# Experts' replies summed by identity matmuls, and the outer film in one run ahead of the convolution

## The chip, the core and the metric

The kernel runs on one core of a Trainium2 chip. The metric is the device time of one execution in microseconds, the median over several runs. Engines are named as in the profile: PE is TensorE's matmul row, PEld its weight loads, DVE is VectorE, ACT is ScalarE, POOL is GpSimd, SP is SyncE. TensorE's clock is granted at one of two levels, 1.2 and 2.4 GHz; the profile shows it as a share (0.50 or 1.00).

## The reference, cut to what matters

The program is a residual stream `x` of 2048 tokens (32 x 64) by 128 features in float32 that passes eight layers: `x = x + layer(layernorm(x))`. The change touches two of them.

The second attention layer (`_L1_xattn_ref`) modulates a convolution over the 64 positions (each of the 128 features has a kernel of its own) by a scale and a shift that come from the attention's context `c_t`:

```python
scale_out, shift_out = jnp.split(c_t @ W_film_out + b_film_out, 2, axis=-1)
y = s4d(x, ...)                       # a causal convolution per feature, as a 64x64 Toeplitz matrix
y = y * (1.0 + mod_gate * scale_out) + mod_gate * shift_out
xt = x_text + y
```

The layer behind it (`_L1_ffn_ref`) is a mixture of eight experts. Each token goes to its two best, and the answers are added:

```python
h = gelu(einsum('td,edf->tef', xf, w1) + b1, approximate=False)
y = einsum('tef,efd->ted', h, w2) + b2
out = einsum('ted,te->td', y, combine)     # combine: softmax over the two best gates, 0 elsewhere
```

`x + out` is then normalised again for the next layer, which needs the mean and variance of each token.

## The kernel before, in words

The stream lies in SBUF as `core.x` [128 partitions, NT = 16 tiles, D = 128]; a chunk is TC = 4 tiles, that is 128x512, and there are NC = 4 chunks. `core.mv` holds each token's mean and variance. The program is a chain of stages.
**The mix stage** (`stage_l1_mix`, L1525). TensorE computes the outer film, per tile one matmul of 128x256 in float32 (scale and shift side by side, `film_out`, L1543 to L1549), and the convolution, for each feature d and each half of the partitions one 64x64 Toeplitz matrix against 64x16 (`convolved`, L1551). A float32 matmul shows as two records in the trace. `p_film` has room for two chunks, so `film_out(c)` for c of 2 and 3 waits until DVE has read chunk c - 2 (`out_ready`). The convolution goes over four blocks of 32 features. The order on TensorE is: film chunks 0 and 1, block 0, film chunk 2, block 1, film chunk 3, blocks 2 and 3 (L1559 to L1566). Beside it ACT writes the normalised stream `z` (`l_text` in the trace), POOL adds an offset to it, and DVE takes scale (L1590) and shift (L1593) of each chunk out of PSUM. When all four chunks are there, DVE multiplies each finished block by the scale (L1598) and adds `z` (L1601). After the fourth block it computes the statistics of all sixteen tiles (L1604, L1608), and the stage ends.

**The experts' stage** (second half of `stage_l1_experts`, L1838, scratch names `l1gb_`). Tokens were scattered by POOL into 39 tiles of slots, one expert a tile. For each tile TensorE turns the tokens, multiplies by the first weights (L2100) and the second (L2109), ACT applies gelu between, DVE scales the answer by the token's gate (L2189), and POOL sends it to `moe_replies` in DRAM by an indirect DMA (L2054). Behind the 39 tiles TensorE turns three weight matrices of a later layer (L3240), and ACT copies them out (L3223). SP waits until all replies have been written, and then loads them in order (L2041): for each of the four chunks two DMAs of 256 KB, the reply of the best expert and that of the second. For each chunk DVE waits for both, adds them (L2196), adds the sum to the stream (L2198) and runs `TileStore`, a helper that computes bn_stats of four tiles (L341), bn_aggr (L346) and a copy of the moments into `core.mv` (L349), each step waiting for the one before it.

Of the kernel before, what the change touches and what calls it, by code (L numbers as in the profile page):

```python
# [10 lines left out]
ALU = mybir.AluOpType  # L11
# [3 lines left out]
P = 128  # L15
B, S, D, DC = 32, 64, 128, 96
N = B * S
NT = N // P
CH = 512
NC = N // CH  # L20
TC = CH // P
# [1503 lines left out]
def stage_l1_mix(core, film, toeplitz, text):  # L1525
# [4 lines left out]
    with Scratch(core, "l1m") as s:  # L1530
# [4 lines left out]
        p_y = s.ps("p_y", [P, D, NT])  # L1535
        p_film = s.ps("p_film", [P, 2, TC, 2 * D])
        minus_ready, film_done, out_ready, z_ready, z_offset, conv_done, scaled_ready, stored, stats_ready = s.sems_of(
            "minus_ready film_done out_ready z_ready z_offset conv_done scaled_ready stored stats_ready")

        with nc.Block() as block:  # L1540
            @block.tensor
            def _(pe):
                def film_out(c):  # L1543
                    if c >= 2:
                        pe.wait_ge(out_ready, 2 * (c - 1))
                    for i in range(TC):
                        t = c * TC + i
                        last = pe.matmul(p_film[:, c % 2, i, :], film.film_ctxT[:, t * P:(t + 1) * P],
                                         film.weights_out[:].rearrange("p n d -> p (n d)"), start=True, stop=True)  # L1549
                    last.then_inc(film_done, 1)  # L1550

                def convolved(b):
                    for d in range(b * BLOCK, (b + 1) * BLOCK):
                        for half in range(2):
                            rows = slice(half * S, (half + 1) * S)
                            last = pe.matmul(p_y[rows, d, :], toeplitz.matrix[rows, :, d], film.mod[rows, :, d], start=True, stop=True)
                    last.then_inc(conv_done, 1)

                film_out(0)  # L1559
                film_out(1)  # L1560
                for loaded in toeplitz.loaded:
                    pe.wait_ge(loaded, 16 * S // toeplitz.GROUPS)
                for b in range(NC):
                    convolved(b)
                    if b < 2:
                        film_out(b + 2)  # L1566

            @block.scalar
            def _(act):
# [268 lines left out]
def stage_l1_experts(core, moe, images):  # L1838
# [5 lines left out]
    E, K, J = 8, 4, moe.TILES  # L1844
# [4 lines left out]
    with ExitStack() as stack:  # L1849
# [6 lines left out]
        with Scratch(core, "l1ga") as s:  # L1856
# [6 lines left out]
            counts, tiles, ended = s.sb("counts", [P, P]), s.sb("tiles", [E, P]), s.sb("ended", [E, J])  # L1863
            p_x = [s.ps(f"p_x{a}", [P, TC, P]) for a in range(2)]
# [128 lines left out]
        with Scratch(core, "l1gb") as s:  # L1993
            inbox = s.sb("inbox", [P, J, moe.WIDTH])
            outbox = inbox[:, :, 0:D]
            replies = rows[:].rearrange("p t k w -> p (t k w)")[:, 0:2 * N].rearrange("p (k t d) -> p k t d", k=2, t=NT)
# [5 lines left out]
            p_x, p_y, p_h, p_g = ([s.ps(f"p_{n}{a}", [P, F]) for a in range(2)] for n in ("x", "y", "h", "g"))  # L2002
            p_c = p_x[0][0:E, :].rearrange("p (i n) -> p i n", n=P)
            p_b = p_y[0][:].rearrange("p (i d) -> p i d", d=D)
            bank = p_g[1]
            (scattered, x_turned, xT_ready, h_done, h_ready, g_ready, y_done, y_ready, returned, c_turned, combT_ready, b_done, b_read, summed,
             stored) = s.sems_of(
# [3 lines left out]
            inbox_loaded = [s.sem(f"inbox_loaded{n}") for n in range(batches)]  # L2011
            w1_loaded = [s.sem(f"w1_loaded{a}") for a in range(AHEAD)]
            replies_loaded = [s.sem(f"replies_loaded{c}") for c in range(NC)]
            store = TileStore(core, s, stored, tiles=TC)
            level3 = Fp4Weights(core, s, bank)
            images.scratch(s, inbox[:].rearrange("p j w -> p (j w)"), hidden_tiles[:].rearrange("p n f -> p (n f)"), (p_x[1], p_y[1]), p_g[0], moe.lower)
            with nc.Block() as block:
# [40 lines left out]
                def _(pe):  # L2058
# [66 lines left out]
                        down(j, e)  # L2125
                    for n, room in enumerate((p_h[0], p_h[1], p_g[0])):
                        level3.turn(pe, n, room)

                @block.scalar
                def _(act):  # L2130
                    def weights(c):
                        act.wait_ge(c_turned, c + 1)
                        act.copy(combT[:, c * TC:(c + 1) * TC, :], p_c[:]).then_inc(combT_ready, 1)

                    images.on_scalar(act, 0)
                    for c in range(NC):
                        weights(c)
                    images.on_scalar(act, 1)
                    for j in range(J):
                        act.wait_ge(h_ready, j + 1)  # L2140
                        if j >= 2:
                            act.wait_ge(y_done, j - 1)
                        act.activation(g[j % 2], h[j % 2], ACT.Gelu).then_inc(g_ready, 1)  # L2143
                    for n, room in enumerate((p_h[0], p_h[1], p_g[0])):
                        level3.keep(act, n, room)

                @block.vector
                def _(dve):
# [34 lines left out]
                    for j in range(J):  # L2183
# [5 lines left out]
                        dve.tensor_scalar(outbox[:, j, :], p_y[j % 2][:, 0:D], inbox[:, j, D + 1:D + 2], None, ALU.mult).then_inc(y_ready, 1)  # L2189
                        if j % 2 and j // 2 < level3.PIECES:  # L2190
                            level3.piece(dve, j // 2)
                    dve.wait_ge(b_read, NC)
                    for c in range(NC):
                        at = slice(c * TC, (c + 1) * TC)
                        dve.wait_ge(replies_loaded[c], 32)
                        dve.tensor_tensor(replies[:, 0, at, :], replies[:, 0, at, :], replies[:, 1, at, :], ALU.add).then_inc(summed, 1)  # L2196
                        dve.wait_ge(summed, c + 1)
                        store(dve, c, lambda out: dve.tensor_tensor(out, core.x[:, at, :], replies[:, 0, at, :], ALU.add))  # L2198

WEIGHTS = (("d2v", 96 * 128), ("img", 128 * 128), ("txt", 128 * 128), ("att0", 128 * 64), ("att1", 128 * 64),
# [1450 lines left out]
```

## Time and profile before

| | |
|---|---|
| time, median of 3 runs | 1134.46 us (1131.89 to 1135.89) |
| the profiled execution's own time | 1131.25 us |
| its span, first to last instruction | 1129.5 us |
| PE busy | 744.5 us (66%), 7859 instructions |
| DVE busy | 746.6 us (66%), 2335 instructions |
| ACT busy | 410.4 us (36%) |
| POOL busy | 377.2 us (33%) |
| mean granted TensorE clock | 0.752 |

Times in the views are microseconds from the start of the span. A line of the timeline is a run of like instructions of one engine: start, length, engine, line of the code, operation, output and inputs, and how many; in brackets the idle time of the engine before it and who ended it. A busy PE is a row of pipelined matmuls, so the length of one record is longer than the distance to the next. A line of the windows gives, for one stretch, the busy time of each engine and the count of its instructions, the granted clock, the share of DMA time and its rate. A DMA's landing time is counted from its issue.

### The profile page before, as it was taken

How to read it: one execution, taken by the hardware profiler on the slowest of the kernel's cores; microseconds unless marked ns; L12 is line 12 of the kernel's file. 1: busy time of each engine (PE TensorE's matmuls, PEld its weight loads, DVE VectorE, ACT ScalarE, POOL GpSimd, SP SyncE). 2: the span in 40 equal slices, each digit the busy share in tenths (PEclk: the TensorE clock that was granted, in tenths of full speed). 3: DMA queues.
4: the chain of work that ended last, by engine and by line, in shares of the span. 5: the costliest groups of instructions: out<-in, count | busy, mean ns of one | idle time of the engine just before them, and what ended most of it. 6: DMA issues, size and time to landing. Idle time of an engine off the chain costs nothing. (4 is left out here: it accounts for less than half of the span.)

```text
span 1129.5 us, 21570 instructions
## 1 busy us (share of the span) xinstructions
PE 744.5 (66%) x7859; PEld 549.2 (49%) x7859; DVE 746.6 (66%) x2335; ACT 410.4 (36%) x789; POOL 377.2 (33%) x470
## 2 busy tenths in 40 slices
PE   4887587566667866462899156449799999922322
PEld 2555344345445844431898045225687878611111
DVE  4898488699992346555787655665365656459985
ACT  3788522333322053321232322325344444332221
POOL 3563899233333040065344000010021212114544
PEclk9999799555556679555999658659799999965555
DMA  8400000011000050013543200000000000000000
GB/s 307 180 2 2 0 1 1 19 54 55 28 2 1 2 93 1 1 68 91 183 152 125 82 1 1 0 1 0 1 2 3 3 2 2 2 1 0 10 9 19
DMA packets 23418, 42.54 MB, mean 38 GB/s; under 512 B 2658, under 2 KB 13507, under 8 KB 22580
## 3 DMA queue, kind: packets, MB, share of 16 engines
q1 hardware_dynamic: 21044, 36.50, 9.7%
q0 software_dynamic: 2272, 4.69, 1.3%
q8 instruction: 63, 1.03, 0.4%
q14 instruction: 39, 0.32, 0.1%
HBM read 22.56 MB, written 8.40 MB: 27 GB/s over the span
## 5 line engine op out<-in xcount | busy, mean ns | idle before, releaser
L3040 POOL TENSOR_TENSOR l3x_probs<-l3x_E,l3x_inv 128x1024 f32<-128x1024 f32 x16 | 30.9, 1932 | 103.4 <-DVE l3x_inv L3079 103.4
L362 ACT ACT_TABLE_LOAD x9 | 11.5, 1283 | 140.9 <-PEq L151 140.9
L3065 DVE TENSOR_REDUCE l3x_top<-l3x_p_s 128x8 f32<-128x512 f32 x32 | 20.6, 687 | 59.5 <-PE l3x_p_s L2911 59.5
L2054 POOL DMA_INDIRECT moe_replies<-l1gb_inbox x39 | 37.9, 972 | 56.7 <-DVE l1gb_inbox L2189 51.8
L2143 ACT ACTIVATE l1gb_hidden<-l1gb_hidden 128x512 f32<-128x512 f32 x39 | 24.6, 630 | 75.0 <-DVE l1gb_hidden L2175 70.5
L2100 PE MATMUL l1gb_p_h<-l1gb_xT,l1gb_w_now 128*128 128x128 f32 x312 | 44.6, 288 | 6.6 <-issue 4.6
L680 POOL TENSOR_TENSOR l0x_kspread<-l0x_kT,l0x_groupmask 128x512 f32<-128x512 f32 x32 | 32.7, 1042 | 40.9 <-ACT l0x_kT L604 40.8
L963 PE MATMUL l0f_p_h<-l0f_hpad,l0f_taps 128*128 128x512 f32 x96 | 43.2, 596 | 3.4 <-DVE l0f_hpad L1025 3.4
L3402 PE MATMUL l3fb_p_h<-identity_bf,l3fb_hq 128*128 128x128 bf16 x64 | 8.3, 311 | 55.6 <-DVE l3fb_hq L3340 55.6
L2100 PEld LDWEIGHTS l1gb_p_h<-l1gb_xT,l1gb_w_now 128*128 128x128 f32 x312 | 39.5, 198 | 10.6 <-issue 8.8
L2109 PE MATMUL l1gb_p_y<-params_l1w,l1gb_hidden 128*128 x312 | 41.1, 275 | 0.8 <-ACT l1gb_hidden L2143 0.8
L3046 POOL TENSOR_TENSOR l3x_xb<-x,out_bias_l_bo 128x128 f32<-128x128 f32 x16 | 7.3, 455 | 98.5 <-DVE x L3096 98.5
L2175 DVE TENSOR_TENSOR l1gb_hidden<-l1gb_p_h,params_l1g 128x512 f32<-128x512 f32 x39 | 26.9, 689 | 19.3 <-issue 11.6
L2109 PEld LDWEIGHTS l1gb_p_y<-params_l1w,l1gb_hidden 128*128 128x128 f32 x312 | 37.9, 192 | 0.9 <-issue 0.9
L2050 POOL DMA_INDIRECT moe_slots<-l1g_rows,l1g_slot_of x32 | 34.8, 1088 | 10.0 <-issue 10.0
L1310 DVE MATCH_REPLACE8 l1a_left<-l1a_best,l1a_left 128x64 f32<-128x64 f32 x192 | 38.0, 209 | 0.0
L2891 PE MATMUL l3x_p_qk<-ctxT,params_l3x 96*128 96x128 f32 x256 | 33.7, 288 | 3.7 <-PEq L151 3.7
L3402 PEld LDWEIGHTS l3fb_p_h<-identity_bf,l3fb_hq 128*128 128x128 bf16 x64 | 6.2, 141 | 61.5 <-DVE l3fb_hq L3340 61.5
L3333 POOL TENSOR_TENSOR l3fb_h_a<-l3fb_h_a,l3fb_h_big 128x512 f32<-128x512 f32 x16 | 25.8, 1635 | 28.1 <-DVE l3fb_h_big L3327 28.1
L2900 PE MATMUL l3x_p_qk<-l3x_xnT,params_l3x 128*128 128x128 f32 x256 | 34.5, 291 | 0.6 <-ACT l3x_xnT L2984 0.6
L2891 PEld LDWEIGHTS l3x_p_qk<-ctxT,params_l3x 96*128 96x128 f32 x256 | 32.3, 205 | 3.9 <-issue 3.9
L2920 PE MATMUL l3x_p_o<-params_l3x,ctxT 96*64 96x512 f32 x128 | 32.4, 629 | 1.3 <-DVE l3x_oT L3091 1.3
(657 smaller groups left out, 2409.8 us busy)
## 6 DMA issues: line engine op xcount, KB each, us to landing
l1gb_w_now<-params_l1w SPq DMA_DIRECT2D x39, 256.0 KB, 2.5
params_l1w<-in_l1w SPq DMA_DIRECT2D x2, 2048.0 KB, 12.0
l_toeplitz<-s4d_lags SPq DMA_DIRECT2D x64, 64.0 KB
moe_slots<-l1f_blank SPq DMA_DIRECT2D x1, 2535.0 KB, 16.1
l1gb_inbox<-moe_slots SPq DMA_DIRECT2D x9, 260.0 KB, 5.3
params_l3x<-in_l3x SPq DMA_DIRECT2D x1, 2048.0 KB, 22.3
l1g_rows<-moe_replies SPq DMA_DIRECT2D x8, 256.0 KB, 5.1
params_l2x<-in_l2x SPq DMA_DIRECT2D x1, 1028.5 KB, 16.0
```

The costliest lines, as they stand in the source:

```text
L680: pool.tensor_tensor(kspread[:, b, :, :], wide(kT[:, b * S:(b + 1) * S].unsqueeze(1), [P, HG, S]), wide(groupmask[:].unsqueeze(2), [P, HG, ...
L963: last = pe.matmul(p_h[:, k, :].rearrange("p (b n) -> p b n", n=S), taps[:, 3 * k + side, :], hpad[:, k, :, side:side + S], start=(side == ...
L1310: last = dve.match_replace(left[:, h, :], best[:, r, h, :], src[:, h, :], TAKEN)
L2050: pool.indirect_dma_start(moe.slots[:, :], bass.IndirectOffsetOnAxis(slot_of[:, k, t:t + 1], 0), rows[:, t, k, :], None).then_inc(scattere ...
L2054: pool.indirect_dma_start(moe.replies[:, :], bass.IndirectOffsetOnAxis(inbox[:, j, D:D + 1].bitcast(I32), 0), outbox[:, j, :], None).then_ ...
L2100: last = pe.matmul(p_h[j % 2][:, k * P:(k + 1) * P], w1_now[j % AHEAD][:, k * P:(k + 1) * P], xT[j % 2][:], start=True, stop=True)
L2109: last = pe.matmul(p_y[j % 2][:, 0:D], g[j % 2][:, k * P:(k + 1) * P], w2[:, bass.ds(e * F + k * P, P)], start=(k == 0), stop=(k == K - 1))
L2175: dve.tensor_tensor(blocks(h[j % 2]), blocks(p_h[j % 2]), wide(w("b1")[:, bass.ds(e * K, K)].unsqueeze(2), [P, K, P]), ALU.add).then_inc(h ...
L2891: last = pe.matmul(p_qk[:, j, :], w("Wk", DC)[:, j * P:(j + 1) * P], core.ctxT[0:DC, t * P:(t + 1) * P], start=True, stop=True)
L2900: last = pe.matmul(p_qk[:, j, :], w("Wq")[:, j * P:(j + 1) * P], xnT[:], start=True, stop=True)
L2920: last = pe.matmul(p_o[a * S:(a + 1) * S, b, :, :], core.ctxT[0:DC, t * P + b * S:t * P + (b + 1) * S], wv[:, a, :], start=True, stop=True)
L3040: pool.tensor_tensor(Pn[:], E[:], wide(inv[:].rearrange("p a j -> p j a").unsqueeze(3), [P, J, 2, S]), ALU.mult)\
```

## The change

In the mix stage TensorE issues all four film chunks first and then the four blocks of the convolution. The wait of chunks 2 and 3 for DVE stays as it was.

In the experts' stage the sums move from DVE to TensorE. Four PSUM banks that the experts' loop used (`p_x`, `p_y`) become one accumulator for each chunk. Behind the weight transposes TensorE waits for the bias sums and for the last use of these banks, and multiplies each chunk of the stream by the identity into its bank. When a chunk's two replies are there, it adds both by two more identity matmuls. ACT copies the bank to `core.x`. DVE computes bn_stats of the chunk's four tiles after the copy, and bn_aggr straight into `core.mv`, one chunk late, so that the wait between the two steps lies behind the next chunk's bn_stats. `TileStore` is no longer used in this stage.

```diff
@@ stage_l1_mix, tensor @@
-                film_out(0)
-                film_out(1)
+                for c in range(NC):
+                    film_out(c)
                 for loaded in toeplitz.loaded:
                     pe.wait_ge(loaded, 16 * S // toeplitz.GROUPS)
                 for b in range(NC):
                     convolved(b)
-                    if b < 2:
-                        film_out(b + 2)
@@ stage_l1_experts @@
+            p_new = (p_x[0], p_x[1], p_y[0], p_y[1])
+            new_stats = s.sb("new_stats", [P, NT, 6])
+            x_kept, stats_ready = s.sem("x_kept"), s.sem("stats_ready")
...
-            store = TileStore(core, s, stored, tiles=TC)
@@ tensor @@
                     for n, room in enumerate((p_h[0], p_h[1], p_g[0])):
                         level3.turn(pe, n, room)
+                    pe.wait_ge(b_read, NC)
+                    pe.wait_ge(xT_ready, J)
+                    pe.wait_ge(y_ready, J)
+                    flat = lambda ap: ap.rearrange("p t d -> p (t d)")
+                    for c in range(NC):
+                        pe.matmul(p_new[c][:], core.ident[:], flat(core.x[:, c * TC:(c + 1) * TC, :]), start=True, stop=False)
+                    for c in range(NC):
+                        pe.wait_ge(replies_loaded[c], 32)
+                        for k in range(2):
+                            last = pe.matmul(p_new[c][:], core.ident[:], flat(replies[:, k, c * TC:(c + 1) * TC, :]), start=False, stop=(k == 1))
+                        last.then_inc(summed, 1)
@@ scalar @@
+                    for c in range(NC):
+                        act.wait_ge(summed, c + 1)
+                        act.copy(core.x[:, c * TC:(c + 1) * TC, :].rearrange("p t d -> p (t d)"), p_new[c][:]).then_inc(x_kept, 1)
@@ vector @@
-                    dve.wait_ge(b_read, NC)
+                    def moments(c):
+                        dve.wait_ge(stats_ready, c + 1)
+                        for t in range(c * TC, (c + 1) * TC):
+                            dve.bn_aggr(core.mv[:, t, :], new_stats[:, t, :])
+
                     for c in range(NC):
-                        at = slice(c * TC, (c + 1) * TC)
-                        dve.wait_ge(replies_loaded[c], 32)
-                        dve.tensor_tensor(replies[:, 0, at, :], replies[:, 0, at, :], replies[:, 1, at, :], ALU.add).then_inc(summed, 1)
-                        dve.wait_ge(summed, c + 1)
-                        store(dve, c, lambda out: dve.tensor_tensor(out, core.x[:, at, :], replies[:, 0, at, :], ALU.add))
+                        dve.wait_ge(x_kept, c + 1)
+                        for t in range(c * TC, (c + 1) * TC):
+                            last = dve.bn_stats(new_stats[:, t, :], core.x[:, t, :])
+                        last.then_inc(stats_ready, 1)
+                        if c:
+                            moments(c - 1)
+                    moments(NC - 1)
```

## Rows read from the trace of the kernel before

**Rows 1.** The chain of waits that ended last, shares of the span by engine.
```profile
DVE 9%; ACT 1%; issue 1%; PE 1%; POOL 0%; POOLq 0%; DVEq 0%
```

**Rows 2.** Timeline of the mix stage: start, length, engine, line, operation, count, idle before.
```profile
350.63 5.46 PE L1548 MATMUL l1m_p_film<-l_film_weights_out,l_film_ctxT 128*128 128x256 f32 x16 [3.32 <-PEq L151]
356.03 7.22 PE L1556 MATMUL l1m_p_y<-l_mod,l_toeplitz 64*64 64x16 f32 x128
356.74 0.68 DVE L1593 TENSOR_TENSOR l_text<-l_text,l1m_p_film 128x512 f32<-128x512 f32 x1
363.18 3.78 PE L1548 MATMUL l1m_p_film<-l_film_weights_out,l_film_ctxT 128*128 128x256 f32 x8
366.89 7.23 PE L1556 MATMUL l1m_p_y<-l_mod,l_toeplitz 64*64 64x16 f32 x128
...
377.76 14.27 PE L1556 MATMUL l1m_p_y<-l_mod,l_toeplitz 64*64 64x16 f32 x256
...
392.07 0.69 DVE L1598 TENSOR_TENSOR l1m_scaled<-l1m_p_y,l1m_scale_out 128x512 f32<-128x512 f32 x1 [5.62 <-PE l1m_p_y L1556]
```

**Rows 3.** Windows, mix stage: busy PE, PEld, DVE, ACT, POOL; PEclk, DMA share, GB/s.
```profile
353.00:354.00 1.00, 1.00 (x4) 0.82 (x3) 0.00 (x0) 1.00 (x4) 0.84 (x1) 0.50 0.00 0
355.00:356.00 1.00, 1.00 (x6) 0.62 (x4) 0.69 (x2) 1.00 (x4) 0.73 (x2) 1.00 0.00 0
...
363.20:366.90 3.70, 3.70 (x12) 2.51 (x10) 0.00 (x0) 0.00 (x0) 0.00 (x0) 0.50 0.00 0
...
385.00:392.10 7.10, 7.03 (x128) 6.92 (x126) 1.41 (x3) 0.00 (x0) 0.00 (x0) 0.50 0.01 2
```

**Rows 4.** Timeline in stretches of a tenth, for the starts of single film records.
```profile
355.29 0.59 PE L1548 MATMUL l1m_p_film<-l_film_weights_out,l_film_ctxT 128*128 128x256 f32 x2
...
355.72 0.38 PE L1548 MATMUL l1m_p_film<-l_film_weights_out,l_film_ctxT 128*128 128x256 f32 x1
```

**Rows 5.** Timeline of the experts' tail: the last expert, and first and last chunk of replies.
```profile
621.33 0.35 DVE L2189 TENSOR_SCALAR l1gb_inbox<-l1gb_p_y,l1gb_inbox 128x128 f32<-128x128 f32 x1 [1.48 <-PE l1gb_p_y L2109]
...
621.58 0.39 PE L3240 MATMUL l1gb_p_g<-identity_bf,l1gb_fp4w_wq 128*128 128x128 bf16 x4
...
624.65 3.87 SPq L2041 DMA_DIRECT2D l1g_rows<-moe_replies  x8
628.47 0.69 DVE L2196 TENSOR_TENSOR l1g_rows<-l1g_rows 128x512 f32<-128x512 f32 x1 [6.78 <-DMA l1g_rows<-moe_replies]
...
629.93 0.29 DVE L341 BATCH_NORM_STATS2 l1gb_x_new_stats<-x 128x6 f32<-128x128 f32 x1
...
630.84 0.18 DVE L346 BATCH_NORM_AGGREGATE l1gb_x_new_mv<-l1gb_x_new_stats 128x2 f32<-128x6 f32 x1
...
630.93 0.28 DVE L346 BATCH_NORM_AGGREGATE l1gb_x_new_mv<-l1gb_x_new_stats 128x2 f32<-128x6 f32 x3
...
640.20 0.17 DVE L349 TENSOR_SCALAR x_mean_var<-l1gb_x_new_mv 128x8 f32<-128x8 f32 x1
```

**Rows 6.** The replies' line: all eight issues, then the third and fourth alone.
```profile
L2041 SPq DMA_DIRECT2D l1g_rows<-moe_replies x8: 320/429/438, 624.6 to 628.1; - x8
...
DMA to landing us min/median/max: 2.8/5.1/6.0
...
L2041 SPq DMA_DIRECT2D l1g_rows<-moe_replies x2: 320/373/426, 625.8 to 626.2; - x2
...
DMA to landing us min/median/max: 3.4/4.2/5.0
```

**Rows 7.** TensorE's timeline in an early layer; ACT's groups: busy, mean ns, idle before.
```profile
129.65 10.54 PE L963 MATMUL l0f_p_h<-l0f_hpad,l0f_taps 128*128 128x512 f32 x24 [0.26 <-DVE l0f_hpad L1025]
...
L1924 ACT COPY l1ga_xnT<-l1ga_p_x 128x512 f32<-128x512 f32 x4 | 2.3, 577 | 4.2 <-PE l1ga_p_x L1882 4.2
```

**Rows 8.** Windows of the experts' tail, TensorE idle; columns as in rows 3.
```profile
627.00:627.25 0.25, 0.00 (x0) 0.00 (x0) 0.00 (x0) 0.00 (x0) 0.00 (x0) 1.00 1.06 336
627.25:627.50 0.25, 0.00 (x0) 0.00 (x0) 0.00 (x0) 0.00 (x0) 0.00 (x0) 0.58 0.68 246
```

## The prediction

> **What bounds the kernel now.** I read the chain of waits first. It ends in the last stage and stops at that stage's barrier: its shares add up to some 12% of the span, most of it DVE [rows 1]. So no single engine bounds the kernel; the stages stand one behind another with a barrier between them, and an edit is worth what it takes off the end of its own stage. The change touches two stages, and I read each in the timeline, then its clock in the windows.
>
> Mix stage (the outer film and the convolution). TensorE runs without a break from 350.63: sixteen film records (two chunks), then convolution block 0 from 356.03, film chunk 2 from 363.18, block 1 from 366.89, film chunk 3, and blocks 2 and 3 from 377.76 [rows 2]. DVE waits 5.62 us for the last block and goes at once, at 392.07, into the last scaling. TensorE therefore sets the end, and whatever shortens its row moves the statistics behind it. The windows show the granted clock: half (1.2 GHz) up to 354, full (2.4 GHz) from 355 at the latest, half again while film chunk 2 runs between two blocks, and half through the last block [rows 3].
>
> Experts' tail. TensorE and ACT have nothing left after the weight transposes; the replies are issued at 624.65, DVE waits for the first chunk until 628.47 and then works four chunks serially until 640.37 [rows 5]. There DVE is the bound: 11.90 us for four chunks, 2.98 each, while the data lands earlier [rows 6].
>
> **Part 1: the film ahead of the convolution.** Nothing is added or removed on TensorE: the same 32 film records and 512 convolution records. Two groups of eight film records leave the space between blocks.
> - What leaves: one group took 366.89 - 363.18 = 3.71 us [rows 2]; the second has the same pattern (x8, as long), so 7.42.
> - What comes: sixteen records directly behind the first sixteen, with the clock already full. One such record follows the last after (355.72 - 355.29) / 2 = 0.216 us [rows 4], so 16 x 0.216 = 3.46. Lower bound on the gain: the same records at half clock, 3.71 / 8 = 0.464 each, which would give 7.42 back. I take the full-clock figure: these records follow film records, not the convolution, and the clock was full for the last of those [rows 3].
> - The convolution: block 3 ran at half clock all through, and its window is wholly busy; blocks 2 and 3 together took 392.0 - 377.8, about 14.2 us, against 7.15 for block 0, which began at full clock (363.18 - 356.03) [rows 2, 3]. So it does not care about the clock, and a convolution with no film between to raise the clock costs nothing.
> - The wait: film chunk 3 needs DVE to have read chunk 1 out of the same PSUM half. DVE ends that at 356.74 + 0.68 = 357.42 [rows 2]. Chunk 2 would occupy TensorE until 355.94 + 8 x 0.216 = 357.67, so the wait is met with 0.25 us to spare. Queued behind it are chunk 3 and the whole convolution: if DVE were late by a hop, a few tenths at most. DVE's own order stays; its sums for chunks 2 and 3 come early and its blocks 0 to 2 are done before block 3 ends. What is late next is again TensorE's last block.
> - Gain 7.42 - 3.46 = 3.96, I take 4.0 (range 0 to 4.2).
>
> **Part 2: the experts' tail.** It removes from DVE eight additions of 128x512 (two a chunk), the carrier memsets and the copy of the moments. It adds on TensorE twelve identity matmuls of 128x512 in fp32 (24 records), on ACT four copies of 128x512, and keeps sixteen bn_stats and sixteen bn_aggr on DVE.
> - Price of a record of 128x512 fp32 at full clock: 24 of them in 10.54 us, the last 0.59 long, so 9.95 / 23 = 0.433 [rows 7], twice the 256-column film record of [rows 4]. At half clock I estimate twice the 0.464 above, 0.93.
> - The x matmuls: 8 x 0.433 = 3.5 us from 621.97, when the last transposes end, to 625.4. Their waits are met (DVE's last scaling ends at 621.68 [rows 5]), and only the new matmuls stand behind them. The first replies land at about 628.4, so the x matmuls are hidden with 3 us to spare. At half clock they'd take 7.4 and be 1 us late.
> - The landings: eight issues from 624.65, the last at 628.1 with 6.0 us, so chunk 3 is in at 634.1; the fourth issue, at 626.2 with 5.0, completes chunk 1 at 631.2 [rows 6]. The replies' transfers and their queue are untouched.
> - TensorE: 4 x 0.433 = 1.73 us a chunk. Chunk 0 from 628.45 to 630.2; chunk 1 from 631.2 to 632.9; chunk 2, whose landing lies between those of 1 and 3 and which I take as in by then, to 634.7; chunk 3 to 636.4, and its last record ends 0.16 after its successor could have started: 636.6.
> - ACT: 0.58 a copy [rows 7], below TensorE's 1.73, so only the last counts: 637.2.
> - DVE: four bn_stats with their wait 630.84 - 629.93 = 0.91, then the moments of chunks 2 and 3, at 0.37 for four bn_aggr (630.84 to 631.21) [rows 5]: 1.65 after the copy, 638.85. Against 640.37 that is 1.5 us less. Bounds: if TensorE were free, the last landing at 634.1 plus one chunk (1.9), copy and DVE gives 638.3, a gain of 2.1; at half clock throughout it is a loss (below).
> - The clock there: TensorE falls idle at 621.97 with the clock full and loses it only at about 627.3 [rows 8]. In the changed kernel it is idle about 3 us, from 625.4 to 628.45, shorter than that; but nothing here shows how so short a pause ends. If the clock drops early in chunk 0, the film shows it back after some 3.5 us of streaming (350.63 to some point past 354, [rows 2, 3]); two or three records late are then made up in part in the gap before chunk 1, and the end moves by 0 to 1 us. I take 1.3 for the part.
>
> The Trainium skill, TensorE: Matmul & The Clock Gate, section "Loop structure matters more than you think", speaks against this part: a loop that waits for a transfer between matmuls lets TensorE go cold, and the matmuls after the wait run cold. The trace bears it out as far as the fall at 627.3 in an idle stretch. By that rule every chunk of replies would run at half clock; the second rival prices that from rows.
>
> **Sum.** 4.0 + 1.3 = 5.3 us. The profiled execution took 1131.25 (span 1129.5 and 1.75 around it), so 1125.95. That execution lies 3.2 us under the median of the runs, 1134.46; the parts are differences, so I take them off the median: 1129.2, -0.47%.
>
> **Rivals.**
> 1. The film gain comes, and the tail gives nothing: the clock falls in the pause and returns late, or a hop of some tenths at each of three engines uses it up. For: TensorE does pause, and the path has two more engine changes. Against: DVE's four serial chunks go away whatever the clock, and copy and statistics of chunks 0 to 2 lie beside the landings. 1134.46 - 4.0 = 1130.5, still faster.
> 2. The replies are summed at half clock throughout. Chunk: 4 x 0.93 = 3.7; 628.45 + 14.8 = 643.3, with copy and DVE 645.5, a loss of 5.1. With the film's 4.0 the net is +1.1: 1135.6, no change. For: the pause. Against: streaming for some 3.5 us brought the clock back at the film.
> 3. The other side: TensorE gets only the low clock at both places. Then the film gains 0 and the tail loses 5.1: 1139.6. It decides once the tail's loss exceeds the film's gain by 3.4 us, that is if both stay low. Against: full clock at 355 is in the trace, directly ahead of the moved records.
> 4. The film part does not shorten TensorE's row, because chunk 3's wait for DVE eats it: DVE would have to be over 3 us late, where it is ready 0.25 us early. Only part 2 is left: 1133.2.
>
> **How the numbers follow.** Forecast 0.62, rival 1 0.17, rival 2 0.08, rival 3 0.04, rival 4 0.05, and 0.04 for something else later in the program, of either sign. A measurement of this kernel tells about 0.3%, 3.4 us, from no change; the runs of before lie 4 us apart. The forecast and most of rival 1 are faster than 1131.06; some of both falls inside through that spread, as do rivals 2 and 4. Faster 0.74, same 0.20, slower 0.06. The range: from a gain of 8 us (all bounds on the good side and the runs' spread) to one of 1, so 1126.0 to 1133.5.
>
> **What would show it.** Right: 32 film records in a row, the last sixteen at about 0.22 us spacing with the clock full; one unbroken convolution of about 28.6 us ending near 388; DVE's last scaling 4 us earlier after the stage's start. In the tail: x matmuls over before the replies land; four records of about 0.43 per chunk, ACT 0.58, the last bn_aggr some 17 us after the last transpose instead of 18.4. Wrong: records of 0.9 in the sums, film records of 0.46, a gap on TensorE before film chunk 3, or DVE statistics that wait on ACT for every chunk past the last landing.

## The result: 7 us less, and the profile after

The changed kernel takes 1127.48 us (median of five runs, 1124.97 to 1127.74), the kernel before, beside it, 1134.46. The ratio is 0.9932, interval 0.9915 to 0.9950: a gain of 5.7 to 9.6 us where 5.3 was forecast. In a second comparison the same two kernels stood at 1129.03 and 1134.57, ratio 0.9945 (0.9932 to 0.9958), a gain of 4.8 to 7.7 us. The profiled execution took 1124.97 with a span of 1123.2; the shares of the chain that ended last are those of before [rows 1].

**Mix stage.** TensorE's timeline, to be laid beside [rows 2]:

```profile
351.23 9.04 PE L1548 MATMUL l1m_p_film<-l_film_weights_out,l_film_ctxT 128*128 128x256 f32 x32 [3.32 <-PEq L151]
360.20 28.36 PE L1556 MATMUL l1m_p_y<-l_mod,l_toeplitz 64*64 64x16 f32 x512
```

All 32 film records take 8.97 us where the same four chunks took 12.8 before (5.40 + 2 x 3.71), and the convolution runs unbroken. The windows of the same stretch (columns as in [rows 3]) give the clock:

```profile
351.20:354.80 3.60, 3.57 (x9) 2.88 (x10) 0.18 (x1) 3.36 (x9) 1.36 (x2) 0.50 0.00 0
...
355.50:356.50 1.00, 1.00 (x7) 0.87 (x6) 0.81 (x2) 1.00 (x4) 0.73 (x2) 1.00 0.00 0
...
358.00:360.10 2.10, 2.10 (x11) 1.66 (x9) 1.43 (x3) 0.00 (x0) 1.06 (x1) 1.00 0.00 0
...
374.00:388.00 14.00, 14.00 (x260) 14.00 (x258) 2.77 (x4) 0.00 (x0) 0.00 (x0) 0.50 0.01 2
```

Half clock for the first 3.6 us, full for the rest of the film, half again in the convolution, as before. The moved records have these lengths, by the groups of the film's line from 356.6 on:

```profile
L1548 PE MATMUL l1m_p_film<-l_film_weights_out,l_film_ctxT x18: 379/379/379, 356.2 to 359.9; 128*128 128x256 f32 x18
```

Eighteen starts lie within 3.7 us, 0.218 apart: there is no gap in front of chunk 3. DVE's timeline shows why; here are its last read of film chunk 1 and the last scaling:

```profile
357.47 0.68 DVE L1591 TENSOR_TENSOR l_text<-l_text,l1m_p_film 128x512 f32<-128x512 f32 x1
...
388.61 0.69 DVE L1596 TENSOR_TENSOR l1m_scaled<-l1m_p_y,l1m_scale_out 128x512 f32<-128x512 f32 x1 [5.63 <-PE l1m_p_y L1556]
```

DVE is done with chunk 1 at 358.15, and eight records of 0.217 back from 360.20, chunk 3 starts at 358.47. The last scaling comes 37.38 us after the first film record, against 41.44 before [rows 2]: 4.06 less.

**Experts' tail.** TensorE's timeline from the weight transposes' end at 618.78:

```profile
618.64 1.96 PE L2133 MATMUL l1gb_p_x<-x,identity 128*128 128x512 f32 x4
620.44 1.88 PE L2133 MATMUL l1gb_p_y<-x,identity 128*128 128x512 f32 x4
625.18 5.16 PE L2137 MATMUL l1gb_p_x<-l1g_rows,identity 128*128 128x512 f32 x8 [2.86 <-DMA l1g_rows<-moe_replies]
630.17 3.66 PE L2137 MATMUL l1gb_p_y<-l1g_rows,identity 128*128 128x512 f32 x8
```

The first two rows are the matmuls of `x`, hidden in the wait for the replies; then chunks 0 and 1 take 5.0 us, chunks 2 and 3 take 3.5. The windows say why:

```profile
624.00:625.00 1.00, 0.00 (x0) 0.00 (x0) 0.00 (x0) 0.00 (x0) 0.00 (x0) 0.86 0.90 262
...
626.00:627.00 1.00, 1.00 (x2) 0.34 (x1) 0.00 (x0) 0.00 (x0) 0.00 (x0) 0.50 0.87 231
...
628.00:629.00 1.00, 1.00 (x4) 0.49 (x3) 0.00 (x0) 0.35 (x1) 0.00 (x0) 0.93 0.89 260
...
630.00:634.00 4.00, 3.83 (x9) 1.44 (x8) 2.44 (x17) 1.31 (x3) 0.00 (x0) 1.00 0.10 38
```

The clock falls at the end of the pause, inside the wait, half is granted over chunk 0, and it is back before 629. ACT's copies and DVE's statistics close the stage; first and last copy, then DVE's last two steps:

```profile
628.65 0.59 ACT L2159 COPY x<-l1gb_p_x 128x512 f32<-128x512 f32 x1 [8.72 <-PE l1gb_p_x L2137]
...
633.86 0.58 ACT L2159 COPY x<-l1gb_p_y 128x512 f32<-128x512 f32 x1 [1.13 <-PE l1gb_p_y L2137]
```

```profile
634.48 0.87 DVE L2214 BATCH_NORM_STATS2 l1gb_new_stats<-x 128x6 f32<-128x128 f32 x4 [0.57 <-ACT x L2159]
635.27 0.62 DVE L2209 BATCH_NORM_AGGREGATE x_mean_var<-l1gb_new_stats 128x2 f32<-128x6 f32 x8
```

From the transposes' end to DVE's last step ("the tail" from here on) it is 17.11 us, against 18.40 from 621.97 to 640.37 before [rows 5].

### The profile page after: what moved, and what is told of

Its sections match the earlier page's. It is cut to its first block and busy times, and to the rows that moved or that the text cites. A ratio compares the mean times of both kernels' runs of the same rounds, so it can differ in the third digit from the quotient of the medians.

```text
span 1123.2 us, 21588 instructions
## 1 busy us (share of the span) xinstructions
PE 748.6 (67%) x7873; PEld 551.3 (49%) x7883; DVE 739.8 (66%) x2315; ACT 412.3 (37%) x793; POOL 377.2 (34%) x470
## 3 DMA queue, kind: packets, MB, share of 16 engines
q1 hardware_dynamic: 21044, 36.50, 9.9%
```

## The experiments

All are compared by two lengths, since stages that no edit touches differ from execution to execution (the first one took 105.3 to 109.7 us in these profiles): the mix stage, from its first film record to ACT's `token_std` of the stage behind, and the tail. Each row has one profile, the runs' median with their number, and the ratio to the kernel before as it was timed beside them. That kernel took 1134.46 us beside the change, 1133.08 beside film_alone, tail_alone, dve_only and keep_warm, 1134.57 beside film_alone_again, after_again, x_late and best, 1133.21 beside film_behind_block0 and by_reply, and 1133.56 beside before_again and tail_alone_again, so the gain of a row is read against its own neighbour and not against the first row. The profiled executions of tail_alone (1135.75) and keep_warm (1129.37) were the slowest of their runs, so a tail in this table need not be the typical one of its row.

| kernel | mix stage | tail | time, runs | ratio to before |
|---|---|---|---|---|
| before | 49.53 | 18.40 | 1134.46 (5) | |
| before_again | 50.61 | 18.35 | 1131.53 (1) | |
| film_alone | 44.94 | 18.54 | 1130.63 (12) | 0.9981 (0.9969 to 0.9992) |
| film_alone_again | 45.15 | 18.41 | 1130.83 (8) | 0.9968 (0.9957 to 0.9979) |
| film_behind_block0 | 48.46 | 18.65 | 1133.11 (1) | |
| tail_alone | 49.19 | 18.60 | 1131.62 (12) | 0.9980 (0.9967 to 0.9993) |
| tail_alone_again | 49.57 | 17.44 | 1127.52 (1) | |
| the change | 45.46 | 17.11 | 1127.48 (5) | 0.9932 (0.9915 to 0.9950) |
| after_again | 45.71 | 17.91 | 1129.03 (5) | 0.9945 (0.9932 to 0.9958) |
| dve_only | 44.98 | 17.23 | 1128.99 (6) | 0.9955 (0.9940 to 0.9970) |
| keep_warm | 45.49 | 16.82 | 1126.10 (6) | 0.9931 (0.9915 to 0.9946) |
| by_reply | 45.27 | 16.24 | 1128.49 (1) | |
| x_late | 45.44 | 20.55 | 1130.77 (1) | |
| best | 45.74 | 15.50 | 1124.02 (5) | 0.9901 (0.9888 to 0.9915) |

**1. The film alone (film_alone, film_alone_again): the kernel before with only the first hunk.**

```diff
-                film_out(0)
-                film_out(1)
+                for c in range(NC):
+                    film_out(c)
...
-                    if b < 2:
-                        film_out(b + 2)
```

> Only the film goes ahead of the convolution; the experts' tail is as before. My theory (two groups of eight film records leave the half clock for the full one): the mix stage is 4.0 us shorter from its first film record to its last bn_aggr, 43.3 us for 47.3, and the time falls by about 4, ratio 0.9965. Rival (most of the measured gain of 7 us lies in the tail or behind it, and the film gives less): under 2.5 us. If the 1.7 us that neither part explains in the two profiles come from the film, this kernel gains 5.5 or more.

> The film alone once more. My theory: mix stage 4.1 to 4.6 us shorter than before in its own profile, ratio 0.9963. Rival (the first result, 2.2 us, was what the edit is worth, because something behind the mix stage gives half of it back): ratio 0.998 again, and a stage behind the mix longer by about 2 us than in the kernel before.

TensorE in the mix stage of the first:

```profile
355.80 8.52 PE L1548 MATMUL l1m_p_film<-l_film_weights_out,l_film_ctxT 128*128 128x256 f32 x32 [3.32 <-PEq L151]
364.25 28.36 PE L1556 MATMUL l1m_p_y<-l_mod,l_toeplitz 64*64 64x16 f32 x512
```

The same picture as in the change without its tail: the stage is 4.6 and 4.4 us shorter than in the profile of before. By the runs the gain is 2.2 (0.9 to 3.5) and 3.6 us (2.4 to 4.9); the second holds the stage's figure, the first does not and is the rival's number (under 2.5). The two profiles show the experts' stage without its tail at 166.5 and 166.2 us where before has 165.5.

**2. The kernel before, profiled once more (before_again).**

> The kernel before, unedited, for a second profile of it. Open: the film alone shortened its own stage by 4.4 to 4.6 us but the program by only 2.2 to 3.7, and its two profiles show the experts' stage at 185.1 and 184.6 where the one profile of before has 183.9. Theory (stages of unchanged code vary from execution to execution): the mix stage comes out at 49.5 and the experts' tail at 18.4 again, within 0.3, while the experts' stage as a whole lies between 183.5 and 185.5 and the first stage differs by some us from 105.5. Rival (the film's move itself lengthens the experts' stage by about 1 us): the experts' stage is again 183.9 within 0.3.

```profile
352.18 6.54 PE L1548 MATMUL l1m_p_film<-l_film_weights_out,l_film_ctxT 128*128 128x256 f32 x16 [3.32 <-PEq L151]
358.65 7.23 PE L1556 MATMUL l1m_p_y<-l_mod,l_toeplitz 64*64 64x16 f32 x128
```

The mix stage missed what was expected: it is 1.08 us longer than in the first profile, all of it in the first sixteen film records (6.47 to the convolution's start, 5.40 in [rows 2]); the window at 356 to 357 is still at half clock. So the stage of before varies by about a microsecond with the moment at which the clock rises, and the film's gain is 3.5 to 5.7 by which profiles one pairs, 4.4 between the means (49.7 of four with the old order, 45.4 of nine with the new). All of this spread lies in the first sixteen records. From the convolution's start to the same end the stage takes 44.13 to 44.15 us in the four profiles and 36.48 to 36.50 in the nine, 7.65 less; the sixteen records that now stand ahead of it cost 16 x 0.218 = 3.49, so the move is worth 4.16, whichever profiles are paired. The tail (18.35) came as expected; the first stage did not, with 105.3 where some us away from 105.5 were expected. The experts' stage came out at 183.79, which speaks for the rival; but without the tail it is 164.9 to 165.5 in the four profiles with the old film order and 165.0 to 166.5 in nine with all film first, so that the two ranges overlap. Why the runs of the film alone gain less than its stage is not settled.

**3. Is it the clock, or the switch between film and convolution (film_behind_block0)?** The change, with film chunks 2 and 3 together behind block 0:

```diff
-                for c in range(NC):
-                    film_out(c)
+                film_out(0)
+                film_out(1)
...
+                    if b == 0:
+                        film_out(2)
+                        film_out(3)
```

> The change, but film chunks 2 and 3 stand together in one run of sixteen records behind convolution block 0, not ahead of it. Same records, one switch instead of two, and a TensorE that comes from the convolution. Theory (what the two groups cost in the kernel before was the low clock): the run starts at half clock, 0.46 a record, and the clock comes back after some 3.5 us of film; so sixteen records take 5.5 to 6 us, between 3.5 in the change and 7.4 before, and the mix stage is 2.0 to 2.6 us longer than the change's 45.5. Rival (the switches between film and convolution cost, at any clock): one switch more than in the change, the records at 0.22, so the group takes 3.5 to 4 and the stage is within 0.5 us of the change's.

TensorE's timeline, then the windows:

```profile
365.01 6.19 PE L1548 MATMUL l1m_p_film<-l_film_weights_out,l_film_ctxT 128*128 128x256 f32 x16
371.13 21.31 PE L1556 MATMUL l1m_p_y<-l_mod,l_toeplitz 64*64 64x16 f32 x384
```

```profile
366.00:367.00 1.00, 1.00 (x4) 0.80 (x3) 0.00 (x0) 0.00 (x0) 0.00 (x0) 0.50 0.00 0
...
369.00:370.00 1.00, 1.00 (x4) 0.81 (x3) 1.00 (x2) 0.00 (x0) 0.00 (x0) 0.50 0.00 0
370.00:371.00 1.00, 1.00 (x6) 0.72 (x4) 0.11 (x1) 0.00 (x0) 0.00 (x0) 0.97 0.00 0
```

The sixteen records took 6.12 us, some 0.46 each until the clock rose at 370, and the stage is 3.0 longer than the change's. The switch is ruled out: a kernel with one switch more and the records at 0.22 would have been within 0.5. The size is over what was expected (2.0 to 2.6), because the rise came after 5 us of film and not after 3.5; 2.75 of the 3.0 lie behind the first sixteen records. What the first hunk gains is the clock, and it has it only because the records follow others that had raised it.

**4. The sums alone (tail_alone, tail_alone_again): the kernel before with only the second part of the diff.**

> Only the sums in PSUM with copies on ACT; the film stands between the blocks as before. My theory: from the end of the last transposes to the last bn_aggr 17.1 us for 18.4, and the time falls by 1.3 to 1.5 us, ratio 0.9987, hardly to be told from none. Rival (the 1.7 us that neither part explains belong to the tail, through what it leaves to the next stages, such as a full clock at their start): a gain of 3 us or more, ratio 0.9975 or lower, and the stages behind the tail shorter in this profile too.

> The sums on TensorE alone, unedited, for a second profile of them: the first showed half clock over the replies of chunks 0 and 1 and a tail of 18.6 us. Theory (whether and for how long the clock is low after the pause differs between executions, and the tail follows it and the landings): the tail lies between 16.8 and 18.6, shorter when the clock is full over chunk 0. Rival (without the film's move the pause always ends at half clock for over 5 us): 18.3 to 18.9 again, and half clock through chunk 1.

TensorE over the replies in the first profile, and the windows of it:

```profile
632.90 6.67 PE L2139 MATMUL l1gb_p_x<-l1g_rows,identity 128*128 128x512 f32 x8 [2.89 <-DMA l1g_rows<-moe_replies]
639.41 3.60 PE L2139 MATMUL l1gb_p_y<-l1g_rows,identity 128*128 128x512 f32 x8
```

```profile
633.00:638.00 5.00, 5.00 (x6) 2.04 (x7) 0.66 (x4) 0.58 (x1) 0.00 (x0) 0.50 0.80 267
638.00:639.00 1.00, 1.00 (x3) 0.35 (x2) 0.21 (x2) 0.00 (x0) 0.00 (x0) 0.54 0.01 2
639.00:640.00 1.00, 1.00 (x4) 0.52 (x3) 0.00 (x0) 0.39 (x1) 0.00 (x0) 1.00 0.00 0
```

Half clock lasts from the first reply to about 639. Chunk 2 starts at 639.41, when the DMA share has been at 0.01 for a microsecond: all replies are in and TensorE is the one that is late. The tail is 18.60 where 17.1 was expected, nothing gained. The runs are 2.3 us faster than before (0.8 to 3.7), more than the theory's 1.3 to 1.5 and less than the rival's 3, and the feed-forward stage further on is shorter in this profile (46.24 for 46.65), as the rival had it. The second profile:

```profile
628.12 1.98 PE L2139 MATMUL l1gb_p_x<-l1g_rows,identity 128*128 128x512 f32 x4 [2.87 <-DMA l1g_rows<-moe_replies]
631.68 1.99 PE L2139 MATMUL l1gb_p_x<-l1g_rows,identity 128*128 128x512 f32 x4 [1.58 <-DMA l1g_rows<-moe_replies]
```

The same code after the same pause at full clock throughout, a wait for chunk 1, and a tail of 17.44. The second text's theory holds and its rival falls.

**5. The change, profiled and timed once more (after_again).**

> The changed kernel once more, beside the film alone on the same chip. My theory (film 4.1 to 4.6 in its stage, tail 0 to 1.8 by how long the half clock lasts over the replies, the rest of the 7 us is the spread of unchanged stages): ratio 0.995 or somewhat below, tail between 17.1 and 18.4 us. Rival (the two parts together are worth 7 us or more): ratio 0.9935 or lower again, and at least 3 us more gain than the film alone.

```profile
630.21 1.98 PE L2137 MATMUL l1gb_p_x<-l1g_rows,identity 128*128 128x512 f32 x4 [3.10 <-DMA l1g_rows<-moe_replies]
634.00 1.98 PE L2137 MATMUL l1gb_p_x<-l1g_rows,identity 128*128 128x512 f32 x4 [1.81 <-DMA l1g_rows<-moe_replies]
```

Full clock here, but chunk 1 came late, its sums starting 7.75 us after the first issue of the replies (7.29 in tail_alone_again), and TensorE waited 1.81 for it: 17.91. Ratio and tail are as the theory had them, and the gain is 2.6 us more than the film's alone, not 3. With film_behind_block0 (its tail is the change's; half clock over chunks 0 and 1, 18.65) there are five profiles of these sums: 17.11, 17.44, 17.91, 18.60, 18.65, mean 17.9, against 18.4 for the four with the old tail. A full clock does not make it the shortest, nor a short spell at half the longest: 17.11 had chunk 0 at half clock, hidden in the wait for the landings of chunks 1 and 2.

**6. The sums left on DVE, without the helper (dve_only).** The change, with the additions on DVE as before, bn_stats and bn_aggr one chunk apart and straight into `core.mv`:

```diff
-                    for c in range(NC):
-                        pe.matmul(p_new[c][:], core.ident[:], flat(core.x[:, c * TC:(c + 1) * TC, :]), start=True, stop=False)
...
-                        act.copy(core.x[:, c * TC:(c + 1) * TC, :].rearrange("p t d -> p (t d)"), p_new[c][:]).then_inc(x_kept, 1)
...
+                        dve.tensor_tensor(replies[:, 0, at, :], replies[:, 0, at, :], replies[:, 1, at, :], ALU.add).then_inc(summed, 1)
+                        dve.wait_ge(summed, c + 1)
+                        dve.tensor_tensor(core.x[:, at, :], core.x[:, at, :], replies[:, 0, at, :], ALU.add).then_inc(x_kept, 1)
+                        if c:
+                            moments(c - 1)
```

> The film ahead of the convolution as in the change, but the replies' sums stay on DVE: two additions of 128x512 a chunk, bn_stats, and bn_aggr straight into the moments and one chunk late, with no copy and no memsets. My theory (the two additions of 0.69 us are what PE took over): a chunk costs 0.72 + 0.73 + 0.87 + 0.36, about 2.7 us, four of them 10.7, so the tail ends about 17.3 us after the last transposes, only 0.2 behind the change. That would mean that two thirds or more of the tail's gain are the helper's waits and copy and not the matmuls. Rival (the gain needs the sums on PE): the tail stays within 0.4 us of 18.4.

DVE's timeline: the start of the second chunk, then from the third chunk's statistics to the last one's:

```profile
634.09 0.69 DVE L2200 TENSOR_TENSOR l1g_rows<-l1g_rows 128x512 f32<-128x512 f32 x1 [0.87 <-DMA l1g_rows<-moe_replies]
...
638.07 0.84 DVE L2207 BATCH_NORM_STATS2 l1gb_new_stats<-x 128x6 f32<-128x128 f32 x4
638.83 0.68 DVE L2200 TENSOR_TENSOR l1g_rows<-l1g_rows 128x512 f32<-128x512 f32 x1
639.54 0.69 DVE L2202 TENSOR_TENSOR x<-x,l1g_rows 128x512 f32<-128x512 f32 x1
640.15 0.37 DVE L2195 BATCH_NORM_AGGREGATE x_mean_var<-l1gb_new_stats 128x2 f32<-128x6 f32 x4
640.44 0.84 DVE L2207 BATCH_NORM_STATS2 l1gb_new_stats<-x 128x6 f32<-128x128 f32 x4
```

A chunk costs DVE 2.37 us (638.07 to 640.44) where it cost 2.98 before, and the tail is 17.23, within the spread of the sums on TensorE and with no clock to depend on. That this meets the expected 17.3 is partly luck: 2.7 a chunk was reckoned, and what was saved there went into a wait of 0.87 for the second chunk's replies, which the text had not counted. In this one profile nothing of the tail's gain had to come from the identity matmuls: the waits and the copy of the helper were as much.

**7. TensorE kept busy through the pause (keep_warm).** Three more identity matmuls of `x` into the last bank ahead of the first reply; the last of them starts the bank afresh, so the sums are the same:

```diff
-                    for c in range(NC):
-                        pe.matmul(p_new[c][:], core.ident[:], flat(core.x[:, c * TC:(c + 1) * TC, :]), start=True, stop=False)
+                    for n, c in enumerate((0, 1, 2, 3, 3, 3, 3)):
+                        pe.matmul(p_new[c][:], core.ident[:], flat(core.x[:, c * TC:(c + 1) * TC, :]), start=True, stop=(3 <= n < 6))
```

> The change with three more identity matmuls of 128x512 between the x matmuls and the first replies (they write a bank that the fourth x matmul then overwrites), so that TensorE is idle for about 0.4 us instead of 2.9. My theory: the clock stays full, chunk 0 of the replies takes 1.73 us instead of 3.4, and the end of the tail does not move (within 0.2 us), because chunk 2 starts on its landing in the changed kernel and nothing of chunk 0's delay is left by then. Rival (the half clock of chunk 0 is carried to the end): the tail ends 0.5 to 1.5 us earlier.

```profile
624.91 4.45 PE L2133 MATMUL l1gb_p_y<-x,identity 128*128 128x512 f32 x10
629.68 1.98 PE L2137 MATMUL l1gb_p_x<-l1g_rows,identity 128*128 128x512 f32 x4 [0.32 <-DMA l1g_rows<-moe_replies]
```

The pause shrinks to 0.32 us and the clock stays full: 16.82, under all five of the change's tails. Against the change's first profile (17.11) that is 0.29 us, between the theory's 0.2 and the rival's 0.5. One profile can't tell a lucky landing from the clock, and chunk 1 did land early here: its sums start 6.63 us after the first issue, against 7.29 and 7.75 in the two profiles above at full clock. But the low clock, which cost the tail 0.7 us or more twice in five, does not occur.

**8. One semaphore for each reply (by_reply).** TensorE adds the first reply of a chunk while the second is still on its way:

```diff
-            replies_loaded = [s.sem(f"replies_loaded{c}") for c in range(NC)]
+            replies_loaded = [[s.sem(f"replies_loaded{c}_{k}") for k in range(2)] for c in range(NC)]
...
-                        pe.wait_ge(replies_loaded[c], 32)
                         for k in range(2):
+                            pe.wait_ge(replies_loaded[c][k], 16)
```

> The change, but each of the eight replies has a semaphore of its own, so TensorE adds the first reply of a chunk as it lands and waits for the second behind it. Theory (the landings set the tail of the change, and TensorE's work behind a chunk's second landing counts): one matmul of 0.87 us instead of two behind the last landing, and the first matmuls of each chunk move into the wait, so the tail is 0.7 to 0.9 us shorter than the change's 17.1 to 17.9: 16.2 to 17.2. Rival (TensorE or ACT and DVE behind it set the tail, not the landings): no more than 0.2 us shorter.

TensorE's timeline from the second chunk on:

```profile
631.64 1.98 PE L2137 MATMUL l1gb_p_x<-l1g_rows,identity 128*128 128x512 f32 x4 [1.06 <-DMA l1g_rows<-moe_replies]
633.46 3.60 PE L2137 MATMUL l1gb_p_y<-l1g_rows,identity 128*128 128x512 f32 x8
```

The tail is 16.24, inside what was expected, and the rival is out. But it is not the last landing that sets the end: TensorE waits 1.06 us for chunk 1's first reply, 6.08 us after the first issue, and from there its twelve records follow each other with 0.1 us lost. What the edit gains is that chunk 1 starts on its first reply. This, too, is one profile, at full clock.

**9. The matmuls of `x` behind the replies (x_late).**

```diff
+                            pe.matmul(p_new[c][:], core.ident[:], flat(replies[:, k, c * TC:(c + 1) * TC, :]), start=(k == 0), stop=False)
+                        last = pe.matmul(p_new[c][:], core.ident[:], flat(core.x[:, c * TC:(c + 1) * TC, :]), start=False, stop=True)
```

> The change with the four x matmuls moved behind the replies of each chunk, so that nothing lies in the wait for the first landing. My theory (in the change they are hidden there): six records a chunk instead of four, 2.6 us at full clock, TensorE becomes the bound and the last bn_aggr comes 3 to 4 us later after the last transposes than in the change, about 20.5 instead of 17.1; and the clock is at half when the first replies come, since TensorE idled as long as in the kernel before. Rival (the x matmuls would find room between the landings): under 1 us later.

```profile
629.08 3.52 PE L2135 MATMUL l1gb_p_x<-l1g_rows,identity 128*128 128x512 f32 x4 [6.38 <-DMA l1g_rows<-moe_replies]
...
637.59 1.02 PE L2136 MATMUL l1gb_p_y<-x,identity 128*128 128x512 f32 x2
...
640.16 1.02 PE L2136 MATMUL l1gb_p_y<-x,identity 128*128 128x512 f32 x2
```

As expected, a chunk is 2.57 us on TensorE, which is now the bound, and the pause of 6.38 us ended at half clock. At 20.55 the tail is 2.15 longer than before: so much would have been lost if the matmuls of `x` were not hidden. A part of that is the half clock over the first four records, 3.36 us.

**10. What the runs point to (best).** keep_warm and by_reply together, and bn_stats read by DVE from PSUM, so that ACT's copy stands beside bn_aggr, now directly behind its own bn_stats, and not ahead of the statistics:

```diff
-                        act.wait_ge(summed, c + 1)
+                        act.wait_ge(stats_ready, c + 1)
...
-                        dve.wait_ge(x_kept, c + 1)
-                        for t in range(c * TC, (c + 1) * TC):
-                            last = dve.bn_stats(new_stats[:, t, :], core.x[:, t, :])
+                        dve.wait_ge(summed, c + 1)
+                        for i in range(TC):
+                            last = dve.bn_stats(new_stats[:, c * TC + i, :], p_new[c][:, i * D:(i + 1) * D])
...
-                        if c:
-                            moments(c - 1)
-                    moments(NC - 1)
+                        moments(c)
```

> The change with three edits in the tail: the fillers that keep TensorE busy up to the first reply, a semaphore for each of the eight replies so that TensorE adds each as it lands, and bn_stats taken by DVE from PSUM, with ACT's copy behind it and beside bn_aggr. My theory: the end follows the last landing (9.8 us after the first issue) by two records, bn_stats and one copy: 12.9 us after the first issue, where the change takes 14.4 and the kernel before 15.7; time 1.5 us under the change, ratio 0.993 or lower. Rival (TensorE's own rate and not the landings set the end): no more than 0.5 us.

DVE's last two steps, and ACT's copy that ends the stage:

```profile
635.92 0.89 DVE L2214 BATCH_NORM_STATS2 l1gb_new_stats<-l1gb_p_y 128x6 f32<-128x128 f32 x4 [0.41 <-PE l1gb_p_y L2137]
636.85 0.38 DVE L2209 BATCH_NORM_AGGREGATE x_mean_var<-l1gb_new_stats 128x2 f32<-128x6 f32 x4
```

```profile
636.85 0.59 ACT L2159 COPY x<-l1gb_p_y 128x512 f32<-128x512 f32 x1 [1.13 <-DVE l1gb_new_stats L2214]
```

The tail, to the copy's end, is 15.50, and it ends 12.81 us after the first issue, where 12.9 was expected. At 1124.02 it is 5.0 us under after_again beside it, and it beats both kernels. The tail accounts for 2.4 of the 5.0 in these two profiles; where the rest lies is not shown.

## Why the prediction came out, point by point

- **What bounds it.** Right. Both stages became shorter by what left their ends.
- **Film, 4.0.** Right in mechanism and in size: 4.06 in the pair of profiles, 4.16 without the first sixteen records, which the edit does not touch. The price of 0.216 a record held (0.218), the convolution took 28.36 without regard to the clock, and experiment 3 shows that the clock is the cause. The 4.4 between the means lies over the range's 4.2 because it contains how the first sixteen records differ: the working took one execution's 5.40 for them, and before_again has 6.47.
- **DVE's wait ahead of chunk 3.** Met with 0.3 us to spare (0.25 was reckoned); rival 4 is out.
- **The `x` matmuls.** 3.7 us, hidden, with 2.9 to spare, where 3.5 and 3 were reckoned; x_late shows the price without the cover.
- **The tail, 1.3.** This is the mis-sized term. The profile of the change gives 1.29 and so looks like a hit, with chunk 0 at half clock and made up in the gap before chunk 1, as the working had it. But five profiles of the same sums give 1.3, 1.0, 0.5, -0.2 and -0.2, mean 0.5. The step that failed is "the end moves by 0 to 1 us": it let the clock return after 3.5 us of streaming, as at the film, and in two profiles of five it was half for some 6. The landing of chunk 1 was mis-sized as well: the working has it 6.55 us after the first issue (631.2 less 624.65), and in after_again its sums start at 7.75, so that 0.5 is left of the gain at full clock. Rival 1's mechanism held in two of five, so 0.17 was too little for it. Rival 2, half clock throughout, occurred in none; its price was too high, too, since a record at half clock took 0.86 and not 0.93. Two of the listed signs of being wrong show in the change's own profile, the slow records over chunk 0 and bn_stats of the last chunk waiting 0.57 us for ACT.
- **The pause.** The rule in the Trainium skill, TensorE: Matmul & The Clock Gate, section "Loop structure matters more than you think", says that matmuls behind a long wait for a transfer run cold; the prediction applied it to pauses of some 3 us. Three of the five profiles agree for the first chunk, after pauses of 2.9 us, and two, after 2.9 and 3.1, do not; x_late agrees, after 6.38.
- **The sum, 5.3.** The runs give 7.0 and 5.5 us between the medians, 7.7 and 6.2 by the ratios. Counted by stages it is 4.2 for the film, 0.5 for the tail, 0.2 for the way from the last statistics to the next stage (1.07 against 1.26; 1.06 in dve_only, so it does not need the matmuls), and 0.4 to 0.5 in the feed-forward stage behind the next one, which the edit does not touch: 46.64 to 46.72 in the four profiles without the new tail, 46.13 to 46.25 in eight of the nine with TensorE's sums (46.55 in the ninth), 46.41 in dve_only. That makes 5.3 to 5.4, the forecast again, but by luck: the tail was 0.8 too large, and the two gains behind it, 0.6 to 0.7, had no term. Why the feed-forward stage is shorter was not tried. The 5.4 lies inside the second comparison's interval (4.8 to 7.7) and just under the first's (5.7 to 9.6); what the rest of the 7.0 is, is not shown. Stages without any edit do move by that much: the attention stage behind the feed-forward one took 195.1 to 195.3 us in after_again, x_late and best, and 196.8 to 196.9 in the other eleven profiles.
- **The range.** Its lower end, 1126.0, is 8.5 us under the median, not the 8 that the text gives for it.

## What to carry to other kernels

Put work whose price follows the clock behind work that has already raised it, and read the clock of the very stretch that it is moved to; that is what the film gained. Before serial steps are handed to another engine, take out the waits and copies among them: on DVE that gave as much here (17.23, one profile) as four PSUM banks and three engines (17.9, the mean of five). Where a row on TensorE waits for transfers, fill the pause and let it start on each transfer by itself, and take the time from several profiles, since one showed the best of five.

## What the runs showed of the hardware

- The same pause does not always end at the same clock: after 2.86, 2.89 and 2.89 us it was half (for about 3, 6 and 6 us of matmuls), after 2.87 and 3.10 it stayed full. In the three the clock fell inside the wait (0.86 in the window at 624 of the change).
- The same sixteen film records behind the same barrier took 5.40 us in one execution of the kernel before and 6.47 in another, because the clock rose later (0.89 in the window at 354, about 3.6 us after the first record; 0.53 in the window at 357, about 5.8 us after it). The rest of the stage repeated within 0.02 us in all profiles of the same order.
- bn_stats of four tiles took 0.89 us from PSUM and 0.87 from SBUF, so reading the sums where they lie cost 0.02.
